# Expert stage: a third buffer for a slot's first weights, copied three slots ahead and behind the turned input

## The edit

A third buffer of the same size is laid in the free space of `mask[0]` behind the ring of results, and slots take the three in turn. The weights of slot s+3 are copied in slot s, instead of those of s+2; the weights of slot 2 are copied ahead of the choice for image 6. Within a slot the copy of the turned input now comes before the copy of the weights. The copy of the weights waits for the up and the gelu of the slot three before, which is the same slot s as before the change.

```diff
-X_RING, Y_RING = 16, 16
+X_RING, Y_RING, W_RING = 16, 16, 3
...
         copy_xt(0)
         copy_xt(1)
+        weights_of(2)
         choose(B - 2, beside_choice)
...
+    third = free[:, 2 * HID + Y_RING * C:2 * HID + Y_RING * C + HID + HC]
+    w1_at = [w1_of[:, 0, :], w1_of[:, 1, :], third]
...
-                mm = pe.matmul(ps_h[s % 2][:, k * P:(k + 1) * P], w1_of[:, s % 2, k * P:(k + 1) * P],
+                mm = pe.matmul(ps_h[s % 2][:, k * P:(k + 1) * P], w1_at[s % W_RING][:, k * P:(k + 1) * P],
...
-                                      bias=w1_of[:, s % 2, HID + k:HID + k + 1])
+                                      bias=w1_at[s % W_RING][:, HID + k:HID + k + 1])
...
-        regs = [dve.alloc_register(f"expert{k}") for k in range(3)]
+        regs = [dve.alloc_register(f"expert{k}") for k in range(W_RING + 1)]
...
-            reg = regs[s % 3]
+            reg = regs[s % (W_RING + 1)]
...
-            if s >= 2:
-                dve.wait_ge(s_up, s - 1)
-                dve.wait_ge(s_gelu, s - 1)
+            if s >= W_RING:
+                dve.wait_ge(s_up, s - W_RING + 1)
+                dve.wait_ge(s_gelu, s - W_RING + 1)
             expert[s] = expert_of(s)
-            dve.tensor_copy(w1_of[:, s % 2, :], tile_of(w1_sb, expert[s])).then_inc(s_w1, 1)
+            dve.tensor_copy(w1_at[s % W_RING], tile_of(w1_sb, expert[s])).then_inc(s_w1, 1)
...
         def slot(s):
             if s + 2 < SLOTS:
-                weights_of(s + 2)
                 copy_xt(s + 2)
+            if s + W_RING < SLOTS:
+                weights_of(s + W_RING)
             result(s)
```

## The computation

```python
def _L1_ffn_ref(x, Wr, br, W1, b1, W2, b2):          # x (8, 1024, 128), E = 8, H = 512
    xt = x.reshape(-1, d)
    route_prob = jax.nn.softmax(xt @ Wr + br, axis=-1)
    routes = jnp.argmax(route_prob, axis=-1)
    def expert_step(acc, inp):
        w1, bb1, w2, bb2, e = inp
        h = jax.nn.gelu(xt @ w1 + bb1, approximate=False)
        y = h @ w2 + bb2
        return (acc + y * (routes == e)[:, None], None)
    ...
t = t + _L1_ffn_ref(_ln_t(t), ...)
```

## Where the time went without the edit

| | us |
|---|---|
| median of 3 runs (lowest, highest) | 1119.66 (1119.33, 1120.3) |
| span of the profiled execution | 1115.8 |
| PE busy | 1062.0 (95%) |
| PE weight load busy | 492.5 (44%) |
| DVE busy | 872.3 (78%) |
| ACT busy | 782.3 (70%) |
| POOL busy | 327.7 (29%) |

### One profiled run, no edit

The page is one execution under the profiler, slowest core; times in us unless marked ns, Lnnn a source line. Parts: engine busy times, 40 slices in busy tenths (PEclk is TensorE's granted clock), DMA queues, the critical chain, the costliest instruction groups (busy, mean ns, idle before and its releaser), DMA issues. The chain is left out here.

```text
span 1115.8 us, 23586 instructions
## 1 busy us (share of the span) xinstructions
PE 1062.0 (95%) x7976; PEld 492.5 (44%) x7984; DVE 872.3 (78%) x1961; ACT 782.3 (70%) x1677; POOL 327.7 (29%) x384
## 2 busy tenths in 40 slices
PE   5999999999999999999999999999989997989996
PEld 2122333333233333323333332332256666889996
DVE  4989988988988988898799889897047876564474
ACT  2168777877787787788788778878857743646664
POOL 4041031104104011310510221003532666575453
PEclk8599999999999999999999999999999997999998
DMA  4507104402700530360071043000060112233364
GB/s 105 113 11 176 23 2 115 96 9 58 152 2 1 147 63 1 80 131 2 5 177 30 1 109 82 2 2 21 1 169 28 34 35 62 66 80 93 93 207 144
DMA packets 58636, 76.09 MB, mean 68 GB/s; under 512 B 15465, under 2 KB 33897, under 8 KB 58521
## 3 DMA queue, kind: packets, MB, share of 16 engines
q1 hardware_dynamic: 53944, 65.50, 24.8%
q0 software_dynamic: 4320, 8.89, 2.4%
q10 hardware_dynamic: 256, 0.20, 0.1%
HBM read 47.64 MB, written 26.65 MB: 67 GB/s over the span
## 5 line engine op out<-in xcount | busy, mean ns | idle before, releaser
L741 DVE TENSOR_REDUCE neg_half<-slot 128x1 f32<-128x512 f32 x1024 | 636.0, 681 | 85.4 <-PE slot L523 82.4
L655 ACT ACTIVATE probs<-ring 128x512 f32<-128x512 f32 x1024 | 534.3, 602 | 101.3 <-PE ring L532 100.8
L532 PE MATMUL ring<-stack_q,stack_k 50*128 50x512 bf16 (+1 forms) x2048 | 417.6, 382 | 0.7 <-issue 0.7
L523 PE MATMUL slot<-stack_k,stack_q 48*128 48x512 bf16 x1024 | 366.6, 392 | 15.1 <-DMA stack_q<-parts_dram 9.3
L566 PE MATMUL acc<-probs,v_sb 128*32 128x512 f32 x2048 | 273.4, 606 | 0.0
L532 PEld LDWEIGHTS ring<-stack_q,stack_k 50*128 50x128 bf16 (+1 forms) x2048 | 131.1, 94 | 234.6 <-issue 171.2
L523 PEld LDWEIGHTS slot<-stack_k,stack_q 48*128 48x128 bf16 x1024 | 95.9, 94 | 166.5 <-DVE neg_half L741 111.7
L1703 ACT ACTIVATE mask<-bank,w_of 128x128 f32<-128x128 f32 x284 | 81.1, 369 | 51.5 <-PE bank L1669 50.6
L441 POOL CAST m_parts<-neg_max 128x16 bf16<-128x16 f32 x32 | 6.3, 198 | 351.6 <-DVE neg_max L747 351.6
L1642 POOL DMA_INDIRECT rows_tok<-mask,x_in x71 | 72.0, 1013 | 59.9 <-DVE mask L1737 54.7
L1669 PE MATMUL bank<-xt,w_of 128*128 128x128 f32 x568 | 78.0, 281 | 6.2 <-DVE w_of L1727 4.4
(11 more groups left out here) (178 smaller groups left out, 1005.3 us busy)
## 6 DMA issues: line engine op xcount, KB each, us to landing
parts_dram<-parts SPq DMA_DIRECT2D x30, 384.0 KB, 5.0
stack_k<-parts_dram SPq DMA_DIRECT2D x32, 192.0 KB, 4.0
stack_q<-parts_dram SPq DMA_DIRECT2D x64, 96.0 KB, 3.8
x_in<-rows_in SPq DMA_DIRECT2D x71, 64.5 KB, 2.1
xp<-in_x SPq DMA_DIRECT2D x8, 512.0 KB, 5.2
stack_k<-parts_dram SPq DMA_DIRECT2D x32, 128.0 KB, 3.5
xr<-in_x SPq DMA_DIRECT2D x8, 512.0 KB, 3.8
out<-zt SPq DMA_DIRECT2D x16, 256.0 KB, 3.4
```

Source lines behind the costliest of these rows:

```text
L523: return pe.matmul(out[:, :], queries(u, BB, q % 2, ht)[rows, qt * P:(qt + 1) * P], stack_k[u % STACK_BUFS][rows, BB, ht, half * HALF:(hal ...
L532: return pe.matmul(out[:, :], stack_k[s % STACK_BUFS][rows, run, ht, kt * P:(kt + 1) * P], queries(s, run, half, ht)[rows, :], start=run = ...
L655: act.activation(probs[:, j % PROBS, h, :], ring[n % S_BANKS][:, :], ACT.Exp).then_inc(s_empty[n % S_BANKS], 1)
L741: dve.tensor_reduce(neg_half[q % 2][:, half, k:k + 1], slot[n % M_BANKS][:, :], AX.X, ALU.max, negate=True).then_inc(m_empty[n % M_BANKS], 1)
```

## Measured

New time over old: 0.9967, so close to no change.

| | before | after |
|---|---|---|
| median (lowest, highest), 20 runs each | 1119.47 us (1115.31, 1122.05) | 1115.22 us (1111.2, 1119.24) |
| ratio, 95% interval | | 0.9967 [0.9955, 0.9979] |
| span of the profiled execution | 1115.8 us | 1113.3 us |

The change makes the kernel 3.7 us faster by the ratio, with an interval of 2.4 to 5.0 us. A second comparison, with 12 runs of the changed kernel, gave 0.9978 [0.996, 0.9995], 2.5 us (0.6 to 4.5).

A forecast was written before the change was run, and what follows sets the result against it. It took TensorE as full behind 1000 us and, from 940 to 1000 us, held up by VectorE's copies. Gaps giving 3.0 us plus 0.8 us estimated: 1119.66 - 3.8 = 1115.9 us, between 1113.9 and 1118.4.

The forecast's parts named there:

- The steady part: Expert stage behind 1000 us: TensorE busy without a gap, slots every 1.9 us; a sooner copy brings nothing, the lead reaches the end.
- The sum of the gaps: Eight waits before up matmuls, 940 to 1000 us: give back 3.0 us, plus an estimated 0.8 us, so 3.8 us.
- The first gap: TensorE's wait of 0.50 us before an up matmul, first of eight between 940 and 1000 us: all 0.50 us comes back.
- The second gap: TensorE's wait of 0.38 us before an up matmul, second of eight between 940 and 1000 us: all 0.38 us comes back.
- The gap of 1.39 us: Seventh of the eight TensorE waits before up matmuls, 940 to 1000 us: 0.35 us of its 1.39 us comes back.
- The 0.8 us: Expert stage: register load partly hidden behind the input's copy, and weight loads' longer waits, give an estimated 0.8 us more.
- The other five gaps: Waits before ups of 0.25, 0.37, 0.32, 0.74 and 0.46 us: give back 0.25, 0.37, 0.32, 0.4 and 0.46 us.
- The prediction's six terms for this stretch: Last six of the eight waits before ups: give back 0.25, 0.37, 0.32, 0.4, 0.35 and 0.46 us.
- The strongest way to the other side: VectorE itself paces 980 to 995 us, TensorE waits almost as long, time stays 1119 us; within 0.2% had chance 0.19.

## Afterwards

### Why the prediction came out right, and which of its terms were off

The forecast was 1115.9 us, faster by 3.8; measured were 1115.22 us and a ratio of 0.9967 [0.9955, 0.9979], and 0.9978 [0.996, 0.9995] in a second comparison.

**The main cause.** A slot is one block of 128 rows of one expert, and its up is TensorE's first group of matmuls for it. TensorE's up of a slot needs the slot's weights and its turned input, both copied by VectorE, and wherever VectorE came late to a slot, the weight copy (0.43 us and about 0.3 us of issue) stood between its arrival and the input's copy. With the weights a slot further ahead, only the input's copy (0.28 us) stands there. From the up of slot 10 to that of slot 20 the kernel before took 24.29 us and the changed one 22.17 and 22.16 in two traces. Both halves of the change are needed. With the third buffer alone and the old order these slots took 24.63 us, and the kernel was no faster (ratio 1.0019 [1.0002, 1.0037]). With the order alone and two buffers the kernel took 1137.85 us (ratio 1.0175 [1.0151, 1.02]): weights that are copied behind the input close a loop of up, turn, input's copy, weight copy and next up, 2.32 us for each slot where TensorE's own work is 1.90.

**The steady part brings nothing.** The prediction said that behind 1000 us TensorE has no gap, so that nothing is gained there and nothing lost of the lead. Right: from slot 20 to the end of the last down it took 103.96 us before and 103.79 and 103.59 after.

**The sum of the gaps was too large.** The prediction took eight waits of TensorE in front of an up, between 940 and 1000 us, gave back 3.0 us of them, and added 0.8 us by estimate. The stage, from slot 0's up to the end of the last down, became only 2.06 us shorter (156.64 to 154.58; 154.40 in the second trace). These terms were off:

- The first gap (0.50 us, in front of slot 3) closed, but a slower clock took its worth. In a kernel with the new order in slots 0 to 20 alone, the up of slot 3 came 1.90 us behind that of slot 2, and 2.56 in the kernel before. In both traces of the changed kernel TensorE's granted clock stayed at half till 8.6 us behind slot 0's up, for 6.2 before, and slots 0 to 3 took 9.42 and 9.44 us for 8.97. The prediction had no term for the clock.
- The second gap (0.38 us, in front of slot 5) was taken away and given back. Slots 3 to 5 took 4.11 us instead of 4.73, but slots 5 to 7 took 6.41 instead of 5.83. In front of slot 7 TensorE works on the normalised last image, and before that it does slot 5's down, which needs slot 5's gelu; ScalarE does this gelu behind its share of the normalising. The normalising began at 960.48 us after and 960.50 before, and TensorE turned the image at 964.26 and 964.29. After the change:

```profile
960.28 0.16 DVE L1406 SCALAR_TENSOR_TENSOR shift<-mv,rstd 128x8 f32<-128x8 f32 x1
960.48 1.65 ACT L1282 ACTIVATE z_all<-t_all,shift,rstd 128x128 f32<-128x128 f32 x4 [0.44 <-DVE shift L1406]
962.04 1.10 ACT L1706 ACTIVATE mask<-bank,mask 128x128 f32<-128x128 f32 x4
...
963.27 1.15 PE L1681 MATMUL bank<-w_sb,mask 128*128 x8 [0.26 <-ACT mask L1706]
...
964.26 0.60 PE L1139 MATMUL bank<-ident,z_all 128*128 128x128 f32 x4
```

  So the up that came sooner had its gelu no sooner. Slots 5 to 7 took 6.40 or 6.41 us in all four traces with the third buffer and the input first, and 5.83 in the kernel before and in the one with the buffer alone.
- The gap of 1.39 us, of which 0.35 was to come back, stayed at 1.39. VectorE paces slots 16 and 17 (two table steps of 1.4 us between them), and the earlier input shifts both ups alike, so the distance between them is 3.51 us before and after. Such a shift is won once in a stretch that VectorE paces, not once for each gap in it.
- The 0.8 us for register loads that hide behind the input's copy and for the weight loads' longer waits was too much. The other five gaps of slots 10 to 20 (0.25, 0.37, 0.32, 0.74 and 0.46 us) were put at 1.80 us together, and 2.12 us came back in these slots. The 0.3 us above the gaps is what shows of the 0.8. The prediction's six terms for this stretch, with the 0.35 us that did not come, make 2.15 us, so they meet the 2.12 by two misses that cancel.

**The strongest way to the other side** was that VectorE itself paces 980 to 995 us and TensorE then waits for the input as long. It holds for a part: with the weight copies of slots 3 to 20 cut to one column of 516, slots 10 to 20 took 21.59 us instead of 22.17, and the wait of 1.39 us stayed whole in the changed kernel. It doesn't hold for the rest, since 2.12 us did come back.

**What stays open.** The traces show 2.1 to 2.2 us of gain in the stage that the change touches, the two comparisons 3.7 (2.4 to 5.0) and 2.5 us (0.6 to 4.5). The second contains the traces' figure; the first lies just above it. There is one trace of the kernel before, and its clock took another course than in the two of the changed kernel: it came back to full 6.2 and 8.6 us behind slot 0's up. In a kernel with the new order in slots 0 to 20 alone, where it came back at 6.3 us, the up of slot 8 was 23.00 us behind that of slot 0, for 23.69 before; then the clock fell to half again and took this lead. Had it not fallen, slot 10 would have come at about 27.5 us for 28.39, by the 4.53 us that the changed kernel took for slots 8 to 10. This is an estimate; such an execution would have gained about 0.9 us more, and no trace here is of one. A gain outside the stage shows in no run. What is seen there is scatter: in seven traces of kernels with the same instructions ahead of it, slot 0's up began between 943.4 and 953.5 us. That the predicted time was met within 0.7 us is thus partly luck. The mechanism was right; the size was 2.1 to 2.2 us in the stage's traces and 2.5 and 3.7 in the two comparisons, for 3.8 predicted, and the terms above say where the sum was too large.

### What to carry to other kernels

When an operation needs two things from one in-order engine, put ahead what doesn't depend on the last step, by one more buffer, and let the thing that closes the loop come first when the engine arrives. The order without the buffer can be far worse than the kernel before (here 1.75% slower), and the buffer without the order brings nothing (a ratio of 1.0019). Cut the stage at fixed instructions and compare the pieces: a gap that closes counts only if no later step with a time of its own takes the lead back, and in a stretch paced by the other engine a shift counts once.

### What the runs showed of the hardware

- The releaser that the trace names for a wait can be a neighbour of the true one. With the third buffer and the old order, waits before ups were put down to the weight copy of another slot, in a buffer that the up doesn't read; the up began at 980.41 us, 0.1 us behind the end of the input's copy. In the kernel before, the waits named after the weights ended 0.1 us behind the input's copy too.
- TensorE's granted clock can fall to half and come back at different moments for the same instructions. Slots 0 to 3 took 9.42 and 9.44 us in two traces of the changed kernel, with the clock at 0.50, that is 1.2 GHz, till 8.6 us behind slot 0's up, and 8.33 us in a kernel with the same instructions there, where it was full from 6.3 us on. Ahead of slot 0's up the clock had been at half from 15.3 to 5.1 us in the first two and from 17.6 to 4.0 us in the third; it fell during a wait of TensorE of 5.1 us in all three. It came back to full and fell again 1.7 us ahead of slot 0's up in the first two and 0.6 us ahead in the third, each time within 1 us of the end of sixteen matmuls of 128x8, and rose behind slot 0 during a stretch without gaps. The Trainium skill, "TensorE: Matmul & The Clock Gate", in "Part 1: The HAM clock gate", says that the chip looks at activity on a beat that runs freely of the kernel, so that one kernel shows different numbers of slow matmuls in different runs; by that rule the difference of 1.1 us is chance of the execution, and the traces agree, as the clock's course differed before slot 0 already.
- The clock can also fall without a long wait of TensorE. In the quicker case it was full from 949.6 us, TensorE's longest wait from there on was 0.78 us, and at 966.7 us, right behind sixteen matmuls of 128x8, the clock fell to half for 3.4 us. Slots 8 to 9 took 3.49 us instead of 1.98. In the kernel before the same sixteen matmuls began at 968.48 us and the clock stayed full. By slot 10 all seven traces stood between 28.37 and 28.65 us behind slot 0.
